# Row maxima of an attention unit cut in two pieces and begun one iteration ahead, in a fused attention and mixture-of-experts kernel

**Profiler page.** One profiled execution on the slowest core, in us unless ns is written; L12 is line 12 of the kernel. 1 busy time (PEld: TensorE's weight loads), 2 busy tenths in 40 slices (PEclk: granted clock), 3 DMA queues, 4 the chain that ended last, 5 costly groups with the idle time before them and its releaser, 6 DMA issues.

```text
span 253.9 us, 4517 instructions
## 1 busy us (share of the span) xinstructions
PE 223.7 (88%) x1779; PEld 182.4 (72%) x1779; DVE 166.7 (66%) x342; ACT 138.5 (55%) x290; POOL 40.9 (16%) x33
## 2 busy tenths in 40 slices
PE   2998777899988888978999889789999997999994
PEld 2488654347866666955799569558997996979994
DVE  1576889865789789939723999397249897520122
ACT  2138601852671375596875555968758863685420
POOL 7510077500500004000015200000152000000000
PEclk9999999999999999999999999999999999999999
DMA  6931771350000000000000000000000000000000
GB/s 159 385 139 47 204 204 45 117 217 2 3 1 3 0 0 3 2 0 4 0 3 0 21 3 3 0 3 0 3 0 25 0 0 3 0 22 3 0 3 21
DMA packets 6946, 10.43 MB, mean 41 GB/s; under 512 B 838, under 2 KB 6158, under 8 KB 6670
## 3 DMA queue, kind: packets, MB, share of 16 engines
q1 hardware_dynamic: 6926, 10.15, 12.6%
HBM read 6.43 MB, written 0.52 MB: 27 GB/s over the span
## 4 chain that ended last, share of the span: by engine, by line
PE 53%; DVE 26%; ACT 11%; issue 4%; DMA 2%; SPq 2%; POOL 1%; DVEq 0%; ACTq 0%; POOLq 0%
PE PB L596 18%; DVE nmax L1024 11%; PE PB L576 5%; PE PB L490 4%; ACT hT L870 4%; PE PB L578 3%; DVE weighted L1109 3%; PE PB L577 3%; ACT pT L802 3%; PE PB L480 3%; DVE weighted L1096 3%; PE PB L462 2%; SPq L273 2%; POOL early L220 1%; PE PB L395 1%
## 5 line engine op out<-in xcount | busy, mean ns | idle before, releaser
L870 ACT ACTIVATE hT<-PB,early_in 128x256 f32<-128x256 f32 x128 | 51.0, 474 | 29.8 <-PE PB L578 29.6
L596 PE MATMUL PB<-w,hT 128*128 128x128 f32 x512 | 63.5, 277 | 0.2 <-DVE xT L1176 0.2
L596 PEld LDWEIGHTS PB<-w,hT 128*128 128x128 f32 x512 | 60.1, 192 | 1.2 <-issue 0.4
L1024 DVE TENSOR_REDUCE nmax<-PB 128x1 f32<-128x512 f32 x64 | 40.1, 684 | 9.9 <-PE PB L462 9.6
L576 PE MATMUL PB<-x2h,w1h 128*128 128x256 f32 x128 | 41.0, 320 | 1.9 <-ACT hT L870 1.1
L802 ACT ACTIVATE pT<-PB 128x512 f32<-128x512 f32 x64 | 35.1, 595 | 13.2 <-PE PB L480 12.9
L1176 DVE SCALAR_TENSOR_TENSOR xT<-PB,comb,xT 128x128 f32<-128x128 f32 x48 | 14.6, 346 | 33.9 <-PE PB L596 33.6
L577 PE MATMUL PB<-x2l,w1h 128*128 128x256 f32 x128 | 35.7, 279 | 0.0
L578 PE MATMUL PB<-x2h,w1l 128*128 128x256 f32 x128 | 35.7, 279 | 0.0
L576 PEld LDWEIGHTS PB<-x2h,w1h 128*128 128x128 f32 x128 | 24.2, 189 | 5.7 <-ACT hT L870 3.4
L417 PE MATMUL PB<-ones 128*128 128x128 f32 x170 | 25.4, 278 | 0.9 <-DVE parts L985 0.9
(11 more groups left out here) (146 smaller groups left out, 281.7 us busy)
## 6 DMA issues: line engine op xcount, KB each, us to landing
pT<-in_w SPq DMA_DIRECT2D x1, 2048.0 KB, 10.6
w<-in_w SPq DMA_DIRECT2D x1, 2048.0 KB
hT<-parts SPq DMA_DIRECT2D x12, 128.0 KB, 2.6
qst<-parts SPq DMA_DIRECT2D x6, 128.0 KB, 2.4
kst<-parts SPq DMA_DIRECT2D x6, 128.0 KB, 2.4
late_in<-in_late SPq DMA_DIRECT2D x1, 718.0 KB, 7.0
pT<-in_cut SPq DMA_DIRECT2D x3, 192.0 KB, 6.5
xT<-in_xT SPq DMA_DIRECT2D x2, 256.0 KB, 4.3
```

The source lines that it names most:

```text
L596: last = mm(PB[:, OUTB[e], t * P:(t + 1) * P], hT[:, k % RING, f, t * P:(t + 1) * P], w2[:, e, f, :], start=(f == 0), stop=(f == FT - 1))
L870: go(hT[:, k % RING, f, :], PB[:, HIDB + f // 2, (f % 2) * UT:(f % 2 + 1) * UT], ACT.Gelu_apprx_tanh, bias=early_in[:, EARLY["b1"]][:, e * ...
L1024: v_.tensor_reduce(nmax[:, u, i, h:h + 1], PB[:, MAXB + n % 2, :], AX.X, ALU.max, negate=True).then_inc(s["smax_red"], 1)
```

**Timings so far.**

- median of 3 runs: 257.46 us (255.14 to 258.35)
- the profiled execution, its time: 255.85 us
- its span: 253.9 us
- TensorE matmul busy: 223.7 us, 88%
- VectorE busy: 166.7 us, 66%
- ScalarE busy: 138.5 us, 55%
- GpSimd busy: 40.9 us, 16%
- granted TensorE clock: 1.00
- chain that ended last: TensorE 53%, VectorE 26%, ScalarE 11%

**Reference program.**

```python
x = x + attention(modulated(x))       # 8 heads of 16, softmax over 512 keys, per batch of 512 tokens
kx = modulated_linear(x)              # per token: 16 heads of 8, heads attend to heads of the same token
scores = einsum('bnhd,bnjd->bnhj', kx, kx) / sqrt(8); out = softmax(scores) @ kx
r = modulated_linear(out)
gate = softmax(r @ Wg + bg); top 2 of 8 experts, renormalised -> combine_w
for e in range(8):
    x = x + (gelu(r @ W1[e] + b1[e]) @ W2[e] + b2[e]) * combine_w[..., e:e + 1]     # 128 -> 512 -> 128
```

**Patch.**

- Maxima of units 2 and 3 are handled in two pieces of four heads (seven pieces in all, with two more load semaphores), each with its own split, transpose, copy and DMA.
- Heads 0 to 3 of unit 3 have their scores and maxima at the end of iteration 0 instead of at the start of iteration 1. Their scores go into the hidden banks, which the last `gelus` of iteration 0 have left; iteration 1 waits for these maxima before its first `up`.
- In iteration 1 the router operations of VectorE stand between the remaining maxima.
- In iterations 0 and 1 a `down` tile alternates with two half heads of probability scores instead of three, all eight first `down` tiles stand among them, ScalarE takes all 16 exponentials before the `gelus` of expert 4, and the second group of values gets a bank of its own.
- The second key products on GpSimd wait for the router's weights of the unit before.

```diff
@@ -239,7 +239,13 @@
-        PIECES = [(0, slice(0, GROUP)), (0, slice(GROUP, H0))] + [(u, slice(0, H0)) for u in range(1, U)]
+        HALF_HEADS = (slice(0, GROUP), slice(GROUP, H0))
+        PIECES = [(0, heads) for heads in HALF_HEADS] + [(1, slice(0, H0))] + [(u, heads) for u in range(2, U) for heads in HALF_HEADS]
+        PIECE_BANK = (SMALL, SMALL, OUTB[1], OUTB[0], SMALL, SMALL, SMALL)
+
+        def pieces_of(v):
+
+            return 2 * v - 1, 2 * v
@@ -248,7 +254,16 @@
-            return OUTB[1] if PIECES[n][0] == 1 else SMALL
+            return PIECE_BANK[n]
+
+        def value_bank(u, g):
+
+            return MAXB if u >= 2 and g else SMALL
+
+        def max_psum(u, h, i):
+
+            n = (u * H0 + h) * TU + i
+            return PB[:, (HIDB if u == U - 1 and h < GROUP else MAXB) + n % 2, :]
@@ -292,9 +307,11 @@
             minus_max(2)
-            for u in range(2, U):
-                minus_max(u + 1)
-                store(u - 2)
+            for n in range(3, 6):
+                minus_max(n)
+            store(0)
+            minus_max(6)
+            store(1)
             store(U - 2)
@@ -353,6 +370,7 @@
                     pool.wait_ge(s["prod_free"], c)
+                    pool.wait_ge(s["comb_ok"], c)
                 key_products(pool, TU - 1).then_inc(s["prod_ok"], 1)
@@ -459,7 +477,7 @@
                         pe.wait_ge(s["smax_red"], n - 1)
-                    mm(PB[:, MAXB + n % 2, :], QST[u // HALVES][0:STACK, h, queries(u, i)], KST[u // HALVES][0:STACK, h, :],
+                    mm(max_psum(u, h, i), QST[u // HALVES][0:STACK, h, queries(u, i)], KST[u // HALVES][0:STACK, h, :],
                        start=True, stop=True).then_inc(s["smax_ps"], 1)
@@ -487,7 +505,7 @@
                     for hh in range(GROUP):
-                        last = mm(PB[PAD * hh:PAD * (hh + 1), SMALL, 0:UT], vaug[:, b * NT + kt, g * GROUP + hh, :],
+                        last = mm(PB[PAD * hh:PAD * (hh + 1), value_bank(u, g), 0:UT], vaug[:, b * NT + kt, g * GROUP + hh, :],
                                   pT[:, g, hh, kt, :], start=(kt == 0), stop=(kt == NT - 1), skip_group_check=True,
@@ -599,7 +617,7 @@
-            FIRST = {0: 2, 1: 3, 3: 4, 4: 5, 5: 6, 6: 7}
+            LATER = {0: {0: 2, 1: 3, 3: 4, 4: 5, 5: 6, 6: 7}, 1: {0: 4, 2: 5, 4: 6, 5: 7}}
@@ -679,83 +697,110 @@
-                if u and v is not None:
+                pe.wait_ge(s["x2_split"], u + 1)
+                if u == 1:
                     pe.wait_ge(s["glog_ok"], u + 1)
+                    pe.wait_ge(s["smax_red"], ((U - 1) * H0 + GROUP) * TU)
                     free_output(u * E - 3)
-                    max_scores(v, 0)
-                pe.wait_ge(s["x2_split"], u + 1)
                 for e in range(RING):
                     for p in range(2):
                         up(u, e, (p,))
                         i = 2 * e + p
                         if i == 3 and u == 0:
                             keys(1)
+                        if u == 0 and i == 4:
+                            max_rows(3)
+                        if u == 1 and i == 3:
+                            pe.wait_ge(s["K2_ok"], v)
+                            max_rows(5)
                         if i == 5:
                             if u:
                                 free_output(u * E - 1)
                             combine_rows(u)
-                        if u == 0 and i in FIRST:
-                            max_scores(v, FIRST[i])
-                        elif u and v is not None and i < 2 * RING - 1:
-                            max_scores(v, i + 1)
+                        if v is not None and i in LATER[u]:
+                            max_scores(v, LATER[u][i])
                         if u == 0 and i == 0:
                             attn_out(1)
                     if e == 3:
                         start_output(u)
-                down(u, 0, 0)
-                down(u, 0, 1)
                 if v is not None:
+                    one, two = pieces_of(v)
+                    pe.wait_ge(s["nmT_ok"], one + 1)
+                    down(u, 0, 0)
                     pe.wait_ge(s["K2_ok"], v)
-                    max_rows(v + 1)
-                up(u, RING)
-                down(u, 1, 0)
-                down(u, 1, 1)
-                pe.wait_ge(s["init_ok"], u + 1)
-                if v is not None:
-                    pe.wait_ge(s[f"nm_ld{v + 1}"], 16 * TU)
-                    prob_scores(v, range(0, 4))
+                    pe.wait_ge(s["init_ok"], u + 1)
+                    pe.wait_ge(s[f"nm_ld{one}"], 16 * TU)
+                    prob_scores(v, range(0, 2))
+                    max_rows(two)
+                    down(u, 0, 1)
+                    prob_scores(v, range(2, 4))
+                    down(u, 1, 0)
+                    prob_scores(v, range(4, 6))
+                    down(u, 1, 1)
+                    prob_scores(v, range(6, 8))
+                    up(u, RING)
+                    down(u, 2, 0)
+                    pe.wait_ge(s[f"nm_ld{two}"], 16 * TU)
+                    prob_scores(v, range(8, 10))
+                    down(u, 2, 1)
+                    prob_scores(v, range(10, 12))
+                    down(u, 3, 0)
+                    prob_scores(v, range(12, 14))
+                    down(u, 3, 1)
+                    prob_scores(v, range(14, 16))
+                    values(v, 0)
+                    values(v, 1)
+                    up(u, RING + 1)
+                    denominators(v)
+                    down(u, RING, 0)
+                    up(u, RING + 2)
+                    down(u, RING, 1)
+                    up(u, RING + 3)
+                    mix_back(c)
+                    down(u, RING + 1, 0)
+                    if v + 1 < U:
+                        pe.wait_ge(s["gelu_ok"], (u + 1) * E * FT)
+                        max_scores(v + 1, 0)
+                    down(u, RING + 1, 1)
+                    mix_out(c)
+                    reciprocals(v)
+                    if v + 1 < U:
+                        max_scores(v + 1, 1)
+                    down(u, RING + 2, 0)
+                    attn_out(v)
+                    gate_scores(c)
+                    if v + 1 < U:
+                        max_scores(v + 1, 2)
+                    down(u, RING + 2, 1)
+                    keys(v)
+                    down(u, RING + 3, 0)
+                    if v + 1 < U:
+                        max_scores(v + 1, 3)
+                    down(u, RING + 3, 1)
                 else:
+                    down(u, 0, 0)
+                    down(u, 0, 1)
+                    up(u, RING)
+                    down(u, 1, 0)
+                    down(u, 1, 1)
+                    pe.wait_ge(s["init_ok"], u + 1)
                     up(u, RING + 1)
-                for p, first in enumerate((4, 7, 10, 13)):
-                    down(u, 2 + p // TU, p % TU)
-                    if v is not None:
-                        prob_scores(v, range(first, first + 3))
-                    elif p == TU - 1:
-                        up(u, RING + 2)
-
-                if v is not None:
-                    pe.wait_ge(s["nmT_ok"], v + 2)
-                    values(v, 0)
-                    up(u, RING + 1)
-                    pe.wait_ge(s["oraw_ok"], v * NG + 1)
-                    values(v, 1)
-                    up(u, RING + 2)
-                    mix_back(c)
-                    denominators(v)
-                up(u, RING + 3)
-                if v is not None:
-                    mix_out(c)
-                elif c is not None:
-                    mix_back(c)
-
-                for e in range(RING, E):
-                    for t in range(TU):
-                        down(u, e, t)
-                        if e == RING and t == 0 and v is not None:
-                            gate_scores(c)
-                    if e == RING and v is not None:
-                        reciprocals(v)
-                    if v is None and c is not None:
-                        if e == RING:
-                            mix_out(c)
-                        if e == RING + 1:
-                            gate_scores(c)
-                    if v is not None:
-                        if e == RING + 1:
-                            attn_out(v)
-                        if e == RING + 2:
-                            keys(v)
+                    for p in range(2 * TU):
+                        down(u, 2 + p // TU, p % TU)
+                        if p == TU - 1:
+                            up(u, RING + 2)
+                    up(u, RING + 3)
+                    if c is not None:
+                        mix_back(c)
+                    for e in range(RING, E):
+                        down(u, e, 0)
+                        down(u, e, 1)
+                        if c is not None:
+                            if e == RING:
+                                mix_out(c)
+                            if e == RING + 1:
```

(119 more changed lines are left out.)

**Predicted.** The prediction took waits in a fixed order, not one engine, to bound the kernel where the change acts. Its terms, -4.5 - 4 + 1.5 = -7 us, took 257.5 to 250.5 us, expected between 246 and 257 us.

**Outcome.** New time over old: 0.963, so faster.

The changed kernel takes 247.25 us (median of 4 runs, 247.15 to 247.85) against 256.8 us before; the ratio is 0.963, 95% interval 0.957 to 0.970. Its profiled execution took 247.24 us with a span of 245.4 us, against 253.9 us.

A forecast was written before the change was run, and what follows sets the result against it.

The forecast's parts named there:

- The middles: Middle windows of iterations 0 and 1: idle time taken back by an earlier probability stretch, 2 us each, -4 us together.
- TensorE's 2.5 us of idle time: Middle window of iteration 1: TensorE shows 2.5 us without work and waits on exponentials.
- The early maxima at the start of iteration 1: First window of iteration 1: loses eight maxima and shrinks from 14.3 to about 10 us, -4.5 us.
- the 8.1 us taken for VectorE's work: First window of iteration 1: VectorE work left without the eight maxima, 13.4 - 5.3 = 8.1 us.
- the floor of 8 us: First window of iteration 1: lower limit of about 8 us for eight halves, from 1.97 us for two in iteration 2.
- The tail of iteration 0: End of iteration 0: gains eight maxima of 5.1 us, which fit but delay normalisation, residual or keys, +1 us.
- Iteration 2: Iteration 2: the later key products cost +0.5 us.
- The rival: Tail of iteration 0 grows by 5.1 us, later tiles slip 2 us per iteration: 263.6 us; chance of slower 0.10.

**Why the prediction held in its sum, and where its terms missed.**

**The main cause.** The kernel became faster mainly because in iterations 0 and 1 the sixteen exponentials start ahead of expert 4 and run beside eight `down` tiles, so TensorE never waits in that stretch: 12.7 us instead of 16.3, twice, with 4.9 us of waits for exponentials gone. With the old order of that stretch and its tail put back alone, the kernel took 256.2 us, 9.0 of the 9.6 us that the change gave. With only expert 4 and its gelus put back ahead of the exponentials, and the last four half heads of scores grouped behind the last `down` tile, it took 254.7 us, 7.4 us more. About 2 us of these 7.4 us are the clock, by an estimate: the median of its mean granted clocks was 0.980 against 0.992, and 0.006 of the mean go with 1.2 us between executions of one kernel. In iteration 0, where the clock of both traces is 1.00, its middle is 2.7 us longer, three quarters of the 3.6 us gained. The early start rests on the two pieces as well: the first four heads' maxima are copied at 95.1 us, 10 us ahead of their scores, where those of all heads were copied at 104.75 us, behind the start of the stretch. No run had the new order with undivided maxima, so the share of the pieces in the gain is not shown.

**The middles, predicted to save 2 us each: mis-sized by nearly half.** This is the term that missed most. They gave 3.6 us each, 7.2 us in all. The prediction named the earlier start of the exponentials, but sized its gain as a part of TensorE's 2.5 us of idle time. The first exponential started 6.0 us after the copy that ends the first window and now starts 1.7 us after it, and the same matmuls fit into what remains without a gap. Idle time by the trace was no ceiling here: a busy matmul record includes its way through the array, and 13.8 us of such records became 12.7 us once the matmuls followed each other closely.

**The early maxima at the start of iteration 1, predicted to save 4.5 us: right in kind, 1.1 us too large.** From the last `down` tile of iteration 0 to the first of iteration 1 the kernel went from 14.6 to 11.2 us, 3.4 us. The move alone is worth what was forecast: with the first four heads' maxima put back this window took 15.5 us, 4.3 us more. The rest of the change gave 0.9 us of it back. Missed was the 8.1 us taken for VectorE's work, which the trace has at 10.35 us. Left out of it were the second split (0.8 us), 0.5 us by which a subtraction in it took longer, more of the key sums (0.7 instead of 0.2 us) and the end of the last pair of early maxima (0.2 us). The chain runs on VectorE until 145.3 us and only then on TensorE, so the floor of 8 us, set by two `up` halves in 1.97 us, was never reached.

**The tail of iteration 0, predicted to grow by 1 us: as forecast.** It grew from 19.6 to 20.4 us. Without the early maxima, in the run that put them back, it took 19.0 us, so they cost 1.5 us there and the new order of the tail gave 0.6 us. VectorE had 5.6 us without work before the first early maximum, so the maxima fit; TensorE stands still for 0.4 us ahead of iteration 1's first `up`, where the program waits for the last pair, as the prediction said. The tail of iteration 1, which got the new order and no maxima, went from 20.0 to 18.9 us; this 1.1 us stood in no term.

**The net of the move.** The run that put the maxima back took 251.2 us as a median, 4.0 us more. In its profiled execution, 4.5 us longer in span, 2.8 us lie in the tail and the window (4.3 less 1.5 us) and 1.6 us in a stretch of low clock in iteration 2.

**The start of iteration 0, not in the sum: +2.1 us.** The changed order adds a split (0.8 us) to the router's operations that VectorE has to do ahead of head 4's maxima, while TensorE gets there earlier, as it no longer waits 0.8 us for the input of its keys. TensorE had no matmul from 95.1 to 97.0 us, and then the granted clock was 0.50, the 1.2 GHz level, for about 3 us:

```profile
96.00:97.00 1.00, 0.00 (x0) 0.00 (x1) 0.93 (x4) 0.07 (x1) 0.00 (x0) 1.00 0.01 3
97.00:98.00 1.00, 0.90 (x3) 0.41 (x3) 1.00 (x2) 0.00 (x0) 0.00 (x0) 0.58 0.01 3
98.00:99.00 1.00, 1.00 (x6) 1.00 (x5) 1.00 (x3) 0.00 (x0) 0.78 (x1) 0.50 0.00 0
99.00:100.00 1.00, 1.00 (x6) 0.65 (x5) 0.34 (x1) 0.47 (x2) 1.00 (x1) 0.50 0.00 0
100.00:101.00 1.00, 1.00 (x6) 0.78 (x5) 0.62 (x2) 0.61 (x2) 0.79 (x1) 0.72 0.00 0
```

These rows are windows of the changed kernel: after stretch and length come busy time and number of instructions on TensorE, its weight loads, VectorE, ScalarE and GpSimd, then the granted clock. An execution with dummy matmuls of 2 us in that wait kept the clock at 1.00 and was 1.1 us shorter up to the end of the window. So in these traces about 1.1 us of the loss are the clock and about 0.9 us VectorE's order; the medians of the two kernels are equal (247.26 and 247.25 us), so the saving is shown for a trace and not for the median. By the Trainium skill, page "TensorE: Matmul & The Clock Gate", Part 1, the gate has two states, and an idle TensorE falls to 4/8 or 1.2 GHz; the 0.50 of these rows agrees.

**Iteration 2, predicted +0.5 us: as forecast.** It took 29.2 instead of 28.6 us. GpSimd's key products now wait for the router's weights and start at 182.8 us, 4.1 us after the keys instead of 1.2 us. There they meet VectorE's own key product, which took 3.73 us instead of 1.36 us and stands on the chain that ended last:

```profile
182.89 3.73 DVE L220 TENSOR_TENSOR early<-early 128x1152 f32<-128x1152 f32 x1 [0.26 <-DVE comb L1207]
...
182.81 2.60 POOL L220 TENSOR_TENSOR early<-early 128x1152 f32<-128x1152 f32 x1 [1.65 <-DVE comb L1207]
```

**The sum.** The prediction had -4.5, -4 and +1.5 us, together -7 us and 250.5 us. The traces give -3.4 us for the start of iteration 1, -7.2 for the middles, +0.8 for the tail of iteration 0 and +0.6 for iteration 2, and beyond the prediction's terms +2.1 for the start of iteration 0 and -1.1 for the tail of iteration 1, together -8.2 us; the other 0.3 us of the 8.5 us between the spans lie ahead of iteration 0. All four terms had the right sign. That the sum came so near is in part luck: the middles gave 3.2 us more than was taken, and a start of iteration 0 that stood in no term took 2.1 us back. The rival, a tail of iteration 0 that grows by the whole 5.1 us of maxima, did not occur.

**The two parts are not additive.** Old interleave with early maxima gains under 1 us on the kernel before; new interleave without them gains 5.9 us (257.1 to 251.2 us), with lower clocks (means of 0.978 to 0.985); both together give 9.6 us. That this is not only the clock is seen in a stretch where it was 1.00 in all four traces: the part from the values of iteration 0 to the first `down` of iteration 1 takes 34.5 us with the new interleave alone, 33.1 us with the early maxima alone, 31.6 us with both, and 34.2 us before. It was not tested which order in the tail makes the difference.

**What to carry to other kernels.**

Where two engines work in turn, ask first how late the slower pair starts, and only then how it is paced: moving one expert's activation behind the exponentials was worth more than the move of 5 us of maxima off a busy engine. Compare windows only between marks of the program that both traces have: a boundary set one `down` tile too early makes the window of iteration 1 look 12.45 us long instead of 11.2, and the tail before it look as if it had shrunk. When work is moved out of a window that an engine paces, count again everything that is left, the spill of the moved work and the extra instructions of a finer split included. A wait for another engine can cost more than its length if TensorE runs dry in it, and an operation of VectorE on SBUF operands, even a small one, must not stand where GpSimd starts a long one.

**What the runs showed of the hardware.**

- A VectorE subtraction of 128x8 with both inputs in SBUF took 2.55 us instead of 0.17 us while a GpSimd product of 2.56 us ran, and a cast of 128x4 at 189.84 us before the change took 1.67 us beside a GpSimd product from 188.89 to 191.48 us. In the changed kernel a subtraction of 128x8 at 146.82 us took 0.65 us beside a GpSimd operation from 146.72 to 147.45 us. Not every operation is held up: reductions from PSUM kept their pace of about 0.64 us beside GpSimd at 98.1 us. The Trainium skill, page "Trainium Architecture — The Big Picture", section "What this means for kernel authors", says that the port pair VectorE and GpSimd share is an exclusive lock; these traces agree.

```profile
189.84 1.67 DVE L1147 CAST gidf<-gidx 128x4 f32<-128x4 uint32 x1
...
188.89 2.59 POOL L220 TENSOR_TENSOR early<-early 128x1152 f32<-128x1152 f32 x1
```

- The clock goes with most of the difference between executions of one kernel. The four with eight dummy matmuls took 246.27, 247.31, 248.96 and 247.21 us at mean granted clocks of 0.998, 0.992, 0.985 and 0.993: about 1.2 us for each 0.006 of the mean. A change in one place can go with a low clock in another: in iteration 2, where a `down` group takes 2.0 us, it took 3.4 us with the early maxima put back, 2.9 us with expert 4 ahead of the exponentials and 3.7 us with the split behind the keys. What brings the clock down there was not tested.
- A dummy matmul of 128x128 in f32 is two instructions in the trace and takes 0.24 us (16 of them 3.84 us), so a filler is sized by its measured time.
